# Last layer's experts: every token through all eight experts, or rows sorted by expert into 23 blocks

### What does this kernel compute?

```python
hn2 = _layernorm(x, ln2_g, ln2_b).reshape(-1, h)
logits = hn2 @ gate_w + gate_b
idx = jnp.argmax(logits, axis=-1)
mid = jax.nn.relu(jnp.einsum('th,ehf->etf', hn2, w1) + b1[:, None, :])   # E = 8, F = 512
y = jnp.einsum('etf,efh->eth', mid, w2) + b2[:, None, :]
moe = y[idx, jnp.arange(hn2.shape[0])]
return x + moe.reshape(b, s, h)
```

### Which lines change?

`experts` is no longer called for the last layer. In its place `routed_experts` finds each row's expert and its place in an order by experts (padded to blocks of 128), scatters the 16 tiles of rows (257 words each: the normed row, the row to which the result is added, the row's number) to DRAM with indirect DMAs of GpSimd, loads them back as 23 blocks of 128 places with one expert each, does one expert's products for each block, and scatters each block's results into the output. The DRAM area is first filled with empty rows, at the start of `stage_l3_attention`. Each block's up weights are copied to a fixed place by VectorE, its down weights are addressed by a register. Semaphores of an earlier stage are cleared to be used again, and the store of the output at the end is gone.

```diff
 def stage_l3_attention(k):
+    nc = k.nc
+    with nc.Block(no_gpsimd_drain=True) as block:
+        @block.gpsimd
+        def _(pool):
+            nc.gpsimd.memset(k.empty[:, 0:2 * P], 0.0)
+            nc.gpsimd.iota(k.empty[:, 2 * P:2 * P + 1].bitcast(I32), pattern=[[1, 1]], base=2 * B * SEQ,
+                           channel_multiplier=1).then_inc(k.l3m_sems["empty_ready"], 1)
+        @block.sync
+        def _(sp):
+            sp.wait_ge(k.l3m_sems["empty_ready"], 1)
+            sp.dma_start(k.l3m_places.rearrange("(j p) w -> p j w", p=P), k.empty.unsqueeze(1).broadcast_to(
+                [P, B * NT + 7, 2 * P + 1])).then_inc(k.l3m_sems["emptied"], 16)
...
+def routed_experts(k, logits_of, gate_row, gate, w1, b1, w2, b2, affine, payload, residual, out):
...
+            @block.gpsimd
+            def _(pool):
...
+                pool.wait_ge(slots_ready, 1)
+                for t in range(T):
+                    if t % NT == 0:
+                        pool.wait_ge(base_ready, t // NT + 1)
+                    nc.gpsimd.indirect_dma_start(places[:], bass.IndirectOffsetOnAxis(slot_id[:, t:t + 1], 0), payload[:, t, :],
+                                                 None).then_inc(scattered, 16)
+                for j in range(BLOCKS):
+                    pool.wait_ge(finished, j + 1)
+                    nc.gpsimd.indirect_dma_start(out, bass.IndirectOffsetOnAxis(rows[:, j, 2 * P:W].bitcast(U32), 0),
+                                                 rows[:, j, P:2 * P], None, bounds_check=T * P - 1,
+                                                 oob_is_err=False).then_inc(stored, 16)
+                pool.wait_ge(stored, 16 * BLOCKS)
+            @block.sync
+            def _(sp):
+                sp.wait_ge(scattered, 16 * T)
+                for g in range(GROUPS):
+                    mine = group_blocks(g)
+                    sp.dma_start(rows[:, mine[0]:mine[-1] + 1, :],
+                                 places[mine[0] * P:(mine[-1] + 1) * P, :].rearrange("(j p) w -> p j w", p=P)).then_inc(rows_loaded[g], 16)
...
+                def up(j):
+                    pe.wait_ge(weights_placed, j + 1)
+                    pe.wait_ge(xT_ready, j // GROUP + 1)
+                    if j >= 2:
+                        pe.wait_ge(act_relu, j - 1)
+                        pe.wait_ge(dve_relu, j - 1)
+                    x = xT[:, j // GROUP % 2, j % GROUP * P:(j % GROUP + 1) * P]
+                    for c in range(CH):
+                        ins = nc.tensor.matmul(ps[:, j % 2 * 2 + c // 2, c % 2 * P:(c % 2 + 1) * P], w1_place[:, j % 2, c * P:(c + 1) * P], x,
+                                               start=True, stop=True)
+                    ins.then_inc(up_ready, 1)
+                def down(j):
+                    at = nc.tensor.value_load(offset[0:1, j:j + 1], min_val=0, max_val=(E - 1) * CH * P)
+                    pe.wait_ge(act_relu, j + 1)
+                    pe.wait_ge(dve_relu, j + 1)
+                    if j >= 2:
+                        pe.wait_ge(finished, j - 1)
+                    for c in range(CH):
+                        ins = nc.tensor.matmul(ps[:, 4 + j % 2, 0:P], hidden[:, j % 2, c, :], w2[:, bass.ds(at + c * P, P)],
+                                               start=(c == 0), stop=(c == CH - 1))
+                    ins.then_inc(y_ready, 1)
...
+                turn_rows(0)
+                up(0)
+                for j in range(BLOCKS):
+                    if j % GROUP == 0 and j // GROUP + 1 < GROUPS:
+                        turn_rows(j // GROUP + 1)
+                    if j + 1 < BLOCKS:
+                        up(j + 1)
+                    down(j)
...
+                def place_weights(j):
+                    at = nc.vector.value_load(offset[0:1, j:j + 1], min_val=0, max_val=(E - 1) * CH * P)
+                    if j >= 2:
+                        dve.wait_ge(up_ready, j - 1)
+                    nc.vector.tensor_copy(w1_place[:, j % 2, :], w1[:, bass.ds(at, CH * P)]).then_inc(weights_placed, 1)
...
-        gating(k, "l3f_gating", XNT, w["l3f_gw"][:], rows["l3f_gate_b"], 1, weights)
-        experts(k, "l3m", XNT, w["l3f_w1"], cols["l3f_b1"], w["l3f_w2"], w["l3f_b2"][:], 4, weights, k.gates[:, 7:8], residual=XN)
+        routed_experts(k, logits, rows["l3f_gate_b"], k.gates[:, 7:8], w["l3f_w1"].rearrange("p e n -> p (e n)"), cols["l3f_b1"],
+                       w["l3f_w2"].rearrange("p c n -> p (c n)"), w["l3f_b2"][:], affine, payload, XN, d["out"])
...
-            sp.dma_start(d["out"].rearrange("(t p) d -> p t d", p=P), k.X[:]).then_inc(stored, 16)
-            sp.wait_ge(stored, 16)
```

More of the change, by code:

```diff
@@ L17 @@
 U32 = mybir.dt.uint32
+I32 = mybir.dt.int32
 U8 = mybir.dt.uint8
@@ L27 @@
 RMS_EPS = 1e-6
-STAGES = 8
 COLS = {}
@@ L98, in sb, with sem @@
         return (ctx or self.ctx).enter_context(self.nc.sbuf_tensor(name, shape, dt))
-    def sem(self, name):
-        return self.ctx.enter_context(self.nc.semaphore(name))
+    def sem(self, name, ctx=None):
+        return (ctx or self.ctx).enter_context(self.nc.semaphore(name))
 class Norm:
@@ L134, in normalize @@
         with nc.Block(no_gpsimd_drain=True) as block:
+            @block.sync
+            def _(sp):
+                for sem in k.used_up:
+                    sp.sem_clear(sem)
             @block.vector
@@ L224, in _ @@
                 copy_turned(B - 1)
+    k.used_up = []
 def normalize_context(k, name, out, scale, shift):
@@ L1614, in stage_l2_attention @@
         (in_ready, projected, act_copied, dve_copied, cleared, q_high_ready, q_placed, v_placed, scored, maxed, expd, turned, dve_took,
-         act_took, summed, inverted, widened, inverse_turned, taken, divided, y_ready, batch_done) = [k.sem("l2x_" + n) for n in (
+         act_took, summed, inverted, widened, inverse_turned, taken, divided, y_ready, batch_done) = [k.sem("l2x_" + n, ctx) for n in (
             "in_ready", "projected", "act_copied", "dve_copied", "cleared", "q_high_ready", "q_placed", "v_placed", "scored", "maxed",
@@ L1619, in stage_l2_attention @@
             "batch_done")]
+        k.used_up = [in_ready, projected, act_copied, dve_copied, cleared, q_high_ready, q_placed, v_placed, scored, maxed, expd,
+                     turned, dve_took, act_took, summed, inverted, widened, inverse_turned, taken, divided, y_ready, batch_done]
         def S(u, first=0, end=KEYS):
@@ L2021, in stage_l2_spectral @@
         S, AT, BT, M = [k.sb("l2f_" + n, [P, P], ctx=ctx) for n in ("S", "AT", "BT", "M")]
+        k.l3m_sems = {n: k.sem("l3m_" + n) for n in ROUTED_SEMS}
         sin_ready, multiplied, copied, y_ready = [k.sem("l2f_" + n) for n in (
@@ L2063, in _, with sb, group_blocks, turn_rows @@
                     nc.vector.scalar_tensor_tensor(out=x, in0=y, scalar=gate, in1=x, op0=ALU.mult, op1=ALU.add)
-def stage_l3_block(k):
+def routed_experts(k, logits_of, gate_row, gate, w1, b1, w2, b2, affine, payload, residual, out):
+    nc, ps, w, X, XNT = k.nc, k.ps, k.w, k.X, k.XNT
+    T, E, CH = B * NT, 8, 4
+    BLOCKS = T + E - 1
+    GROUP = 4
+    GROUPS = (BLOCKS + GROUP - 1) // GROUP
+    W = 2 * P + 1
+    places = k.l3m_places
+    with ExitStack() as ctx:
+        def sb(n, shape, dt=F32):
+            return k.sb("l3m_" + n, shape, dt, ctx)
+        score, below, best, index = sb("score", [P, T, E]), sb("below", [P, T, E]), sb("best", [P, T]), sb("index", [P, T])
+        chosen, chosenT = sb("chosen", [P, T + 1, E], F32R), sb("chosenT", [E, T * P])
+        tri, tri_r, ones_r = sb("tri", [P, P]), sb("tri_r", [P, P], F32R), sb("ones_r", [P, P], F32R)
+        thresholds, numbers, earlier = sb("thresholds", [P, T]), sb("numbers", [P, BLOCKS]), sb("earlier", [P, E, E])
+        past, filled, before = sb("past", [P, E, T]), sb("filled", [P, E]), sb("before", [P, E, E])
+        first, end, place = sb("first", [P, E]), sb("end", [P, E]), sb("place", [P, T, E])
+        slot, slot_id = sb("slot", [P, T]), sb("slot_id", [P, T], U32)
+        ended, expert, offset = sb("ended", [P, BLOCKS, E]), sb("expert", [P, BLOCKS]), sb("offset", [P, BLOCKS], I32)
+        b1_parts, b1_block = sb("b1_parts", [P, BLOCKS, CH, E]), sb("b1_block", [P, BLOCKS, CH])
+        rows, xT = sb("rows", [P, BLOCKS, W]), sb("xT", [P, 2, GROUP * P])
+        hidden, w1_place = sb("hidden", [P, 2, CH, P]), sb("w1_place", [P, 2, CH * P])
+        (constants_ready, copies_ready, logits_ready, chosen_ready, counted, slots_ready, turned, copied, bias_ready, base_ready,
+         offsets_ready, weights_placed, biases_ready, scattered, rows_turned, xT_ready, up_ready, act_relu, dve_relu, y_ready,
+         finished, stored) = [k.l3m_sems[n] for n in ROUTED_SEMS[:22]]
+        rows_loaded = [k.l3m_sems[f"rows_loaded{g}"] for g in range(GROUPS)]
+        def group_blocks(g):
+            return range(g * GROUP, min((g + 1) * GROUP, BLOCKS))
+        with nc.Block(no_gpsimd_drain=True) as block:
+            @block.gpsimd
+            def _(pool):
```

(192 more changed lines are left out.)

### What did one profiled run look like?

The page is one execution under the profiler, slowest core; times in us unless marked ns, Lnnn a source line. Parts: engine busy times, 40 slices in busy tenths (PEclk is TensorE's granted clock), DMA queues, the critical chain, the costliest instruction groups (busy, mean ns, idle before and its releaser), DMA issues. The chain is left out here.

```text
span 2146.1 us, 41682 instructions
## 1 busy us (share of the span) xinstructions
PE 1822.2 (85%) x11967; PEld 1242.1 (58%) x11967; DVE 1311.0 (61%) x3184; ACT 1145.1 (53%) x2105; POOL 539.0 (25%) x424
## 2 busy tenths in 40 slices
PE   5679899877777699989989998977978888879998
PEld 3557555645566457757757756764553333457776
DVE  5633476449999766566656656647878888531111
ACT  4133356245555477567657756733744677533433
POOL 2000011138888533224223322411113000000000
PEclk9879899889989899999999999987987899979999
DMA  2300000000000000000000000001000000000000
GB/s 74 134 1 0 0 1 0 1 1 1 1 1 1 1 1 1 2 2 1 1 2 2 1 2 2 1 22 58 1 1 1 1 1 1 1 1 0 0 0 20
DMA packets 8576, 18.30 MB, mean 9 GB/s; under 512 B 1307, under 2 KB 5855, under 8 KB 7647
## 3 DMA queue, kind: packets, MB, share of 16 engines
q1 hardware_dynamic: 8415, 16.34, 2.1%
HBM read 15.29 MB, written 1.05 MB: 8 GB/s over the span
## 5 line engine op out<-in xcount | busy, mean ns | idle before, releaser
L1975 DVE COPY l2x_probsT<-ps 128x384 f32<-128x384 f32 x256 | 142.8, 558 | 190.2 <-PE ps L1799 188.3
L1904 ACT ACTIVATE product_keys<-ps,l2x_neg_max 128x589 f32<-128x589 f32 x256 | 192.9, 754 | 109.1 <-DVE l2x_neg_max L1969 54.9
L1397 POOL TENSOR_TENSOR l1f_sums<-l1f_sim 128x2048 f32<-128x2048 f32 x64 | 231.2, 3644 | 66.4 <-DVE l1f_sim L1479 37.7
L1416 PE MATMUL ps<-ident,l1f_chosen 128*128 128x128 f32 x1024 | 148.3, 295 | 68.2 <-DVE l1f_chosen L1514 47.4
L1969 DVE TENSOR_REDUCE l2x_neg_max<-ps 128x1 f32<-128x589 f32 x256 | 194.3, 760 | 11.1 <-PE ps L1783 11.1
L1458 ACT ACTIVATE ps<-l1f_sums,l1f_bias 128x1024 f32<-128x1024 f32 x128 | 142.9, 1119 | 92.5 <-DVE l1f_chosen L1514 74.2
L684 PE MATMUL ps<-XNT,early_experts 128*128 x384 | 180.3, 606 | 14.0 <-PEq L676 14.0
L1799 PE MATMUL ps<-ident,product_keys 128*128 128x128 f32 (+1 forms) x1280 | 182.7, 273 | 6.0 <-DVE l2x_probsT L1975 3.4
L1708 POOL TENSOR_TENSOR l2x_q_low<-early_experts,l2x_q_high 64x512 fp32r<-64x512 f32 x128 | 162.9, 1273 | 83.9 <-ACT l2x_q_high L1878 68.3
L1416 PEld LDWEIGHTS ps<-ident,l1f_chosen 128*128 128x128 f32 x1024 | 122.1, 150 | 99.2 <-DVE l1f_chosen L1514 71.4
L2294 DVE TENSOR_REDUCE l3f_neg_max<-ps 128x1 f32<-128x512 f32 x256 | 159.7, 683 | 30.4 <-PE ps L2205 30.4
(11 more groups left out here) (401 smaller groups left out, 3468.8 us busy)
## 6 DMA issues: line engine op xcount, KB each, us to landing
early_experts<-in_l0f_w SPq DMA_DIRECT2D x2, 1024.0 KB
early_experts<-in_l3f_w SPq DMA_DIRECT2D x1, 2048.0 KB, 7.5
product_keys<-in_l3f_w SPq DMA_DIRECT2D x1, 2048.0 KB, 12.0
product_keys<-in_l1f_wq SPq DMA_DIRECT2D x1, 1024.0 KB, 6.9
product_keys<-in_l1f_wqT SPq DMA_DIRECT2D x1, 1024.0 KB, 8.8
out<-X SPq DMA_DIRECT2D x1, 1024.0 KB, 4.5
w_l1f_downT<-in_l1f_downT SPq DMA_DIRECT2D x1, 512.0 KB, 9.7
w_l1f_up<-in_l1f_up SPq DMA_DIRECT2D x1, 512.0 KB, 10.4
```

The source lines that it names most:

```text
L1397: nc.gpsimd.tensor_tensor(sums[:, n % SUM_SLOTS].rearrange("p h (i j) -> p h i j", i=K), sim[:, t % 2, h:h + 2, :].unsqueeze(3).broadcast_ ...
L1416: ins = nc.tensor.matmul(TURNED[:, c * P:(c + 1) * P], chosen[:, n % CHOSEN_SLOTS, c * P:(c + 1) * P], k.ident[:], start=(h == 0 and c % 4 ...
L1904: nc.scalar.activation(probs[:, u % 2, :], S(u), ACT.Exp, bias=neg_max[:, u % 2:u % 2 + 1], accum_out=total[:, pair, i, j:j + 1]).then_inc ...
```

### How fast was the old version?

| what | value |
|---|---|
| time, median of 3 | 2150.85 us |
| the profiled execution's own time | 2147.84 us |
| its span | 2146.1 us |
| TensorE busy | 1822.2 us, 85% of the span |
| VectorE, ScalarE, GpSimd busy | 1311.0, 1145.1, 539.0 us |
| TensorE in 1950 to 2000 us | 50.00 of 50.00 us busy, granted clock 1.00 |
| TensorE in 1860 to 1900 us | 25.35 of 40.00 us busy, granted clock 0.73 |
| chain of waits, last layer's `experts` lines | up products (L684) 5%, down products (L692) 5% |

### What was predicted before the run?

TensorE alone bounds the last layer's experts; TensorE begins near 1943 us, 23 blocks take 67 us to 2010, the last scatter lands near 2015; against 2146 about 130 saved, 2150.85 less 130 is 2021 us, 8 in 10 between 1985 and 2065.

### Did it help?

Change in run time: -7.2%.

The kernel with the change takes 1994.18 us (median; 1992.12 to 1995.55) against 2151.32 us for the kernel before in the same comparison: a ratio of 0.9276, 95% interval 0.9264 to 0.9288, so 157 us less. The two profiled executions have spans of 1993.8 and 2146.1 us, 152.3 us apart; they are single executions, of which the one before (2147.84 us) lies at the low end of its kernel's times and the one after (1995.55 us) is the longest of its kernel's, and that is the reason for the 5 us between the two differences.

What follows compares the result with a forecast made beforehand.

Steps and rivals of the forecast that it cites:

- all of the products lay on the path: Last layer's experts: up and down products, 118.2 and 119.3 us of unbroken TensorE work, with 243 us at stake on the path.
- a block takes 2.9 us: Expert blocks: about 1.9 us of matmuls and transpose share, with copies, register loads and waits 2.9 us; 67 us for 23.
- ranking ends near 1908 us: Ahead of the blocks: logits at 1898 us, then a dozen small dependent operations, bias products beside them, ending near 1908.
- 16 scatters take 27 us, 1.2 to 2.2 us each: GpSimd after ranking: estimated without a profile row; with landing and reading back of the first group, TensorE begins near 1943.
- the last scatter lands 5 us after the blocks: Kernel's end: blocks end at 2010 us and the last scatter lands near 2015 us.
- The ways to the other side: Cases against the forecast: costly scatters (kernel 2185 us) or slower TensorE (at most 44 us); chance of a slower kernel 0.03.
- one scatter costs 7 us: GpSimd's scatters of 128 rows: the 16 and the 23 would take 273 us, the kernel 2185 us; held unlikely.
- a slow clock would double the matmuls of all blocks: Expert blocks: slower TensorE could double 23 x 1.9 us, costing at most 44 us; no chance of its own given.
- The block that fills the DRAM area: Empty fill ahead of the new stage: hundreds of microseconds to land; its block costs a few microseconds.

### Why was the prediction right, and where steps were off?

The prediction was 2021 us, between 1985 and 2065; it took 1994.2 us. The direction and the main mechanism, products left out on the path, were right. One term, the time of a block, was mis-sized by 22 us, and two smaller steps ahead of the blocks missed and cancelled.

**What made the kernel faster.** The last layer computed all eight experts for every row, 128 pairs of tile and expert; sorted by expert it computes 23. From the first to the last product the trace shows 234.3 us before and 45.4 us after. Leaving out half of the pairs in the kernel before, without any sorting, took 113 us away (2152.1 to 2038.0 us), 112.1 us by the spans or 1.75 us a pair. At that price the 105 pairs are worth 184 us. The clock does not carry it: before, TensorE was granted 0.52 from 1900 to 1910 us and 1.00 from there to 2135 us; after, it had 1.00 in all but the first 4 us of the products.

**That all of the products lay on the path** was said, and holds: TensorE was busy without a gap from the first of them to the last, and half of the pairs left out gave 112.1 us, half of the 224 us that 128 pairs take at 1.752 us.

**That a block takes 2.9 us** is the step that failed. The 1.9 us of matmuls in it were right; the 1.0 us on top, for copies of weights, register loads and hand-offs, should have been nothing. A block takes 1.79 us, and 45.4 us were needed for 23 blocks with their transposes (2.4 us) and a start at the lower clock (about 2 us more), in place of 67. With the copies and register loads removed the kernel took 1994.16 us, no change; with each block's products issued twice it took 2036.45 us, 42 us more, which is 23 times 1.79 us and a little. The code itself said it: `up` of the next block is issued ahead of `down` of this one, with two places for everything, so ScalarE's two relus and VectorE's 1.4 us a block (two relus 0.60, one result 0.35, one copy 0.43) run during the other block's matmuls, as the timeline of one block shows:

```profile
1948.60 1.06 PE L2204 MATMUL ps<-l3m_xT,l3m_w_place 128*128 128x128 f32 x8
...
1949.50 1.06 PE L2215 MATMUL ps<-product_keys,l3m_hidden 128*128 x8
1949.54 0.43 DVE L2318 COPY l3m_w_place<-early_experts 128x512 f32 x1 [0.39 <-issue]
1949.70 0.62 ACT L2255 ACTIVATE l3m_hidden<-ps,l3m_b_block 128x128 f32<-128x128 f32 x2 [1.16 <-PE ps L2204]
1949.88 0.60 DVE L2334 TENSOR_SCALAR l3m_hidden<-ps,l3m_b_block 128x128 f32<-128x128 f32 x2
...
1950.39 1.06 PE L2204 MATMUL ps<-l3m_xT,l3m_w_place 128*128 128x128 f32 x8
1950.59 0.35 DVE L2324 SCALAR_TENSOR_TENSOR l3m_rows<-ps,gates,l3m_rows 128x128 f32<-128x128 f32 x1
```

Work of engines that fit under the binding one is not added to it; the prediction first found that they fit and then added them. This one term is 22 of the 27 us by which the forecast was high; the other 5 us are the distance between two single profiled executions (152 us apart) and the medians (157 us apart), not a step of the sum.

**That ranking ends near 1908 us** was 7 us early: the first scatter started at 1915.1 us. Some 4 us of it is an execution that ran later from long before. The rest is that the first scatter waited not for the ranks, which were there at 1910.4 us, but for the bias products, which the prediction had put beside the ranking and which stand behind the transposes in TensorE's queue: 17 counting matmuls, 16 transposes and 4 bias products took 9.2 us, all at a granted clock of 0.50. The rows of VectorE, TensorE and GpSimd:

```profile
1910.19 0.17 DVE L2294 CAST l3m_slot_id<-l3m_slot 128x16 uint32<-128x16 f32 x1
...
1911.32 7.19 PE L2185 MATMUL ps<-w_l3f_b,l3m_chosenT 8*128 8x128 f32 x32
...
1915.11 1.22 POOL L2144 DMA_INDIRECT l3m_places<-l3f_payload,l3m_slot_id  x1 [17.18 <-DVE l3f_payload L2298]
```

TensorE had been at 0.50 in the last 5 us of the norm, where it was busy for 2.7 us in short pieces, and through the logits. The Trainium skill, "TensorE: Matmul & The Clock Gate", Part 1 (the clock gate), says that the throttled clock is the default and that activity releases it, with only two levels; the rows agree on the two levels, 0.50 from 1895 us to 1941.6 us and 1.00 from 1947.9 us on, in the blocks. They also show a stretch of work that did not release it: from 1904.2 to 1918.5 us TensorE was busy without a gap, with the counting matmuls, transposes and bias products, and stayed at 0.50. No run shows why, nor what the head would take at the full clock.

**That 16 scatters take 27 us, 1.2 to 2.2 us each** was an estimate without a row. They took 1.26 us each from start to start and 20.8 us together. This gave back what the ranking had lost, and TensorE began at 1943.7 us where 1943 had been forecast: two misses that cancel, not a forecast that was right in its parts. With the scatters taken away the kernel took 1976.85 us, so they cost 17 us of the time and not their full 28.6 us with landing and reading.

**That the last scatter lands 5 us after the blocks** was right: 4.7 us.

**The ways to the other side.** That the kernel would get slower because one scatter costs 7 us is refuted by the 1.26 us. That a slow clock would double the matmuls of all blocks, at up to 44 us, came true for the first products only, at about 2 us. The block that fills the DRAM area, priced at a few microseconds and left out of the sum, had cost nothing by the time the logits began.

The balance by the spans: 184.0 us for 105 pairs, 5.0 us more because the old stage had 10.1 us beside its pairs (a slow start, transposed weights, biases) and the new one 5.1 us (a slow start, transposes, and 0.04 us more a block than a pair took before), 3.6 us at the end; against 36.1 us ahead of the blocks and 4.1 us of later start, which is the execution's and not the change's. That is 152.4 us, where the spans differ by 152.3 us.

### What carries over to other kernels?

Where an engine is busy without a gap, work left out is worth its start-to-start time, read from the timeline (1.75 us a pair here) and not from summed busy times, which overlap (1.855). When new work comes in stages with two places each, take the largest engine's time as the pace and add nothing for the others if they fit under it; keep the allowance for what stands in series, here 36 us ahead of the first block. After the change that head is the next place to look: the scatters wait for bias products that wait behind transposes on a TensorE at half clock.

### What did the runs show of the hardware?

An indirect DMA that GpSimd issues for 128 rows takes it 0.96 us (rows of 1028 bytes, in) or 0.98 us (rows of 512 bytes, out), twice the bytes at the same price; the next can start 0.30 us later, and the median from issue to landing was 2.7 us.

Two of the 16 scatters were longer than the rest but for the first, and each ran beside an operation of VectorE with all operands in SBUF. The timeline of the kernel with the change, VectorE and GpSimd:

```profile
1920.43 0.96 POOL L2144 DMA_INDIRECT l3m_places<-l3f_payload,l3m_slot_id  x1 [0.30 <-issue]
...
1920.85 1.41 DVE L2307 TENSOR_TENSOR l3m_b_parts<-w_cols,l3m_ended 128x736 f32<-128x736 f32 x1
1921.69 1.36 POOL L2144 DMA_INDIRECT l3m_places<-l3f_payload,l3m_slot_id  x1 [0.30 <-issue]
...
1924.48 0.43 DVE L2318 COPY l3m_w_place<-early_experts 128x512 f32 x1 [1.28 <-issue]
1924.62 1.16 POOL L2144 DMA_INDIRECT l3m_places<-l3f_payload,l3m_slot_id  x1 [0.30 <-issue]
1925.23 0.43 DVE L2318 COPY l3m_w_place<-early_experts 128x512 f32 x1 [0.32 <-issue]
```

The scatter at 1920.43 us, which began with 0.13 us left of an operation of 0.18 us and ahead of the others beside it, took its 0.96 us; the two that began while VectorE was at work took 1.36 and 1.16 us. With the copies of weights taken away every scatter after the one beside the long operation took 0.96 us, and that one 1.34 us. The Trainium skill, "SBUF — State Buffer", section "Who interferes with whom", says that VectorE's copies in a two-port mode, and its operations with two inputs in SBUF against reads of GpSimd, take a pair of ports that the two engines share, and that whoever comes second waits until the other's instruction is done. For the scatters the rows agree in direction and order, and the size stays under what VectorE had left to run: 0.20 us more with 0.29 us left of the copy, 0.40 us more with 0.57 us left of the other. For VectorE they do not: its long operation began at 1920.85 us beside a scatter already at work and took 1.41 us, against 1.43 us in the kernel without scatters, and the copy at 1925.23 us began beside one and took the same 0.43 us as in the blocks. That the copies caused the 0.20 us is shown by taking them away; for the long operation it is read from the order alone, in three traces (1.36, 1.33 and 1.34 us). It costs 0.6 us here in all.
